# One stage for the projection, the group norm and the depthwise convolution of the wavelet bands

## The chip, the cores and the metric

The kernel runs on one core of a Trainium2 chip. The metric is the device time of one execution in microseconds (us); lower is better. The core has a matrix engine (TensorE, PE in the profile, with its weight loads as PEld), VectorE (DVE), ScalarE (ACT), GpSimd (POOL) and SyncE (SP, which here only issues transfers). Each engine works through its own queue in order; they meet through semaphores. SBUF (here the tile ARENA and its neighbours) is the on-chip memory, PSUM (PS, eight banks of 128 x 512 fp32) holds the results of matmuls.

## The reference, cut to what matters

The input is x of 4 x 128 x 64 x 64 in fp32, four images of 128 channels. Four layers run one after another: an attention block (L0), a transformer block (L1), a wavelet block (L2) and a convolution block with an 8 x 8 FFT filter (L3). The change is inside L2:

```
x1 = x[:, :, 0::2, 0::2]; x2 = x[:, :, 1::2, 0::2]; x3 = x[:, :, 0::2, 1::2]; x4 = x[:, :, 1::2, 1::2]
ll = (x1 + x2 + x3 + x4) * 0.5
lh = (-x1 - x2 + x3 + x4) * 0.5
hl = (-x1 + x2 - x3 + x4) * 0.5
hh = (x1 - x2 - x3 + x4) * 0.5
high = jnp.concatenate([lh, hl, hh], axis=1)                 # 384 channels of 32 x 32
# _sparse_attn(ll): softmax over the top half of the scores of 8 heads, then
out = jnp.einsum('bhnm,bhmd->bhnd', attn, v)                 # (1024 queries)
out = _conv1x1(out, proj_w)
ll_out = _group_norm(out, g, b, 32)
# _high_enhance(high):
y = conv_general_dilated(h, dw_w, ..., feature_group_count=C)  # depthwise, 3 x 3, padding SAME
y = silu(_group_norm(y, g1, b1, 32))
y = _group_norm(_conv1x1(y, pw_w), g2, b2, 32)
high_out = h + alpha[0] * y
x_rec = _iwt(ll + ll_out, high_out[:, :C], high_out[:, C:2 * C], high_out[:, 2 * C:])
out = x + 0.1 * x_rec                                        # then a feed-forward block on out
```

The two halves, attention on ll and convolution of the three high bands, depend on each other only at the inverse transform.

## The kernel before, in words

A hardware loop goes over the 4 images. Its body is cut into 18 stages. At the end of each stage every one of the four computing engines drains, adds one to a semaphore, and waits until all four have done so (`stage_end`, L278; its wait and drain show as L282). Work of two stages therefore never overlaps. The order inside a stage is written out by hand, one list for each engine. In every image the two stages of the change come after the long stage of the top-k attention (stage 12) and before the one of the pointwise convolution of the bands (stage 15).

The first of the two (stage 13), engine by engine:

- TensorE spreads the softmax sums over the channels with four matmuls (L654, banks 0 to 3), waits for the divided attention output `O2`, projects it (L658, banks 4 and 5), and sums the group statistics (`group_sums`, L650, bank 7).
- VectorE takes four reciprocals of the spread sums (L1506), multiplies `O2` by them (L1509), takes the statistics of the projection (`bn_stats`, L1513) and runs `group_norm` (L1473 to L1499): small operations with two waits, one for TensorE's group sums, one for ScalarE's square root (L952). Then it adds the normalised result `AO` to `LL` (L1517), zeroes the three padded band images `PAD` of 34 x 34 (L1519), forms four sums and differences of the quarters of the halved input, `TMPB` (L1523 to L1526), and the three bands in the inside of `PAD` (L1528 to L1530).
- ScalarE loads its table of functions and takes the square root (L952), writes `AO` from PSUM (L956), and copies the whole input at half scale into `XHB` (L958).
- GpSimd has nothing to do.

The second (stage 14): TensorE convolves bands 0 and 1, in two halves each, with nine diagonal weight matrices (L669, banks 0 to 3; a fp32 matmul shows as two records, so 36 matmuls are 72 records). VectorE convolves band 2 with nine taps of its own (L1537 for the first, L1539 for the others, a drain after each), takes the statistics of its own band (L1542) and of the four halves in PSUM (L1545), and runs `group_norm` for the three bands together; TensorE gives its group sums again by L650, in 18 records. ScalarE then applies SiLU (L964).

SyncE starts the load of the next image into `XIN` when VectorE releases it through `xin_free`, after L1513; it is wanted at the start of the next image.

Of the kernel before, what the change touches and what calls it, by code (L numbers as in the profile page):

```python
# [7 lines left out]
ALU = mybir.AluOpType  # L8
# [14 lines left out]
S2 = 32  # L23
# [60 lines left out]
def build(nc, x, weights, consts, out, nb=B):  # L84
    nc.disable_value_cache = True
    ctx = ExitStack()
    with ctx:
# [136 lines left out]
        def events(*names):  # L224
# [23 lines left out]
        gn_stats, gn_sums, gn_var, gn_sd, gn_ready = events("gn_stats", "gn_sums", "gn_var", "gn_sd", "gn_ready")  # L248
        o2_taken, o2_divided, o2_made, ao_done = events("o2_taken", "o2_divided", "o2_made", "ao_done")
        dw2_made, pw2_made, ho_made = events("dw2_made", "pw2_made", "ho_made")  # L250
        u1_made, u1_copied, u2_ready, u2_made, u2_copied, u3_ready = events(
            "u1_made", "u1_copied", "u2_ready", "u2_made", "u2_copied", "u3_ready")
        (xp_made,) = events("xp_made")
# [19 lines left out]
        LOWEST, RANGE = -0.25 - 2.0 ** -12, 0.5 + 2.0 ** -11  # L273

        block = ctx.enter_context(nc.Block())
        STAGES = 18

        def stage_end(eng, b, at):  # L278

# [28 lines left out]
        def _(pe):  # L308
# [123 lines left out]
            with pe.Fori(0, nb) as b:  # L432
# [218 lines left out]
                    last.then_inc(gn_sums, 1)  # L651

                for j in range(4):
                    mm(PS[:, j, :], k("zsel"), O2[:, j // 2, chunk(j % 2)], start=True, stop=True).then_inc(z2_spread, 1)  # L654
                pe.wait_ge(o2_divided, b + 1)
                for t in range(2):
                    for g in range(2):
                        last = mm(PS[:, 4 + t, :], w("proj2")[:, g * C:(g + 1) * C], O2[:, g, chunk(t)],  # L658
                                  start=(g == 0), stop=(g == 1))
                    last.then_inc(o2_made, 1)  # L660
                group_sums(0, 1, "g4")
                stage_end(pe, b, pe_at)

                for g in range(2):
                    for t in range(2):
                        for tap in range(9):
                            src = PAD[g].rearrange("p (y x) -> p y x", x=S2 + 2)[:, 16 * t + tap // 3:16 * t + tap // 3 + 16,
                                                                              tap % 3:tap % 3 + S2]
                            last = mm(PS[:, 2 * g + t, :].rearrange("p (y x) -> p y x", x=S2),  # L669
                                      DG[:, (9 * g + tap) * 128:(9 * g + tap + 1) * 128], src,  # L670
                                      start=(tap == 0), stop=(tap == 8))
                        last.then_inc(dw2_made, 1)
                group_sums(1, 3, "g12")
                stage_end(pe, b, pe_at)
                for o in range(3):
# [75 lines left out]
        def _(act):  # L751
# [49 lines left out]
            with act.Fori(0, nb) as b:  # L801
# [148 lines left out]
                def group_sd(g, tiles):  # L950
                    act.wait_ge(gn_var, b * 5 + (g + 1))
                    go(SDG[:, 0:tiles], VAR[:, 0:tiles], ACT.Sqrt, bias=EPS6).then_inc(gn_sd, 1)  # L952

                group_sd(0, 1)
                act.wait_ge(gn_ready, b * 5 + 1)
                go(AO.rearrange("p (t n) -> p t n", t=2), PS[:, 4:6, :], ACT.Identity,  # L956
                   bias=SH(0)[:, 0:1], scale=SC(0)[:, 0:1]).then_inc(ao_done, 1)
                go(XHB, X[:, :], ACT.Copy, scale=0.5).then_inc(xh2_made, 1)  # L958
                stage_end(act, b, act_at)
                group_sd(1, 3)  # L960
                act.wait_ge(gn_ready, b * 5 + 2)
                for g in range(3):
# [49 lines left out]
        def _(pool):  # L1012
# [9 lines left out]
            with pool.Fori(0, nb) as b:  # L1022
                stage_end(pool, b, pool_at)
                with pool.Fori(b * (NCH // 2), b * (NCH // 2) + NCH // 2) as u:
                    for s in range(1, STEPS - 1):
                        pool.wait_ge(L0.p_ready, u * STEPS + (s + 3))
                        if s == 1:
                            pool.wait_ge(L0.sum_used, u + 1)
                        else:
                            pool.wait_ge(L0.p_summed, u * L0_SUMS + (s + 2))  # L1030
                        pool.sem_inc(wait_passed, 1)
                        nc.gpsimd.tensor_tensor(PSUMS[0], P[0] if s == 1 else PSUMS[0], P[s % 4],  # L1032
                                                ALU.add).then_inc(L0.p_summed, 1)
                stage_end(pool, b, pool_at)
                stage_end(pool, b, pool_at)
                for n in range(4, 10):
                    if n in (4, 8):
                        base = b * (2 * NCH) + (n == 8) * NCH
                        for t in range(NCH):
                            pool.wait_ge(ln_xh, base + (t + 1))  # L1040
                            pool.sem_inc(wait_passed, 1)
                            nc.gpsimd.tensor_scalar(XLN[:, chunk(t)], XH[:, t % 2, :], w("ln1w" if n == 4 else "ln2w"),
                                                    w("ln1b" if n == 4 else "ln2b"), ALU.mult, ALU.add).then_inc(ln_out, 1)
                    if n == 5:
                        for h in range(H1):
                            nc.gpsimd.memset(KS[h][96:98, :], 1.0)
                    if n == 6:
                        with pool.Fori(b * (2 * NCH), b * (2 * NCH) + 2 * NCH) as u:
                            for j in range(L1_SUMS):
                                pool.wait_ge(L1.p_ready, u * STEPS + (2 * j + 4))  # L1050
                                if j == 0:
                                    pool.wait_ge(L1.sum_used, u * (L1_SUMS // 2) + 1)
                                if j >= 3:
                                    pool.wait_ge(L1.sum_used, u * (L1_SUMS // 2) + ((j - 3) // 2 + 2))
                                pool.sem_inc(wait_passed, 1)
                                nc.gpsimd.tensor_tensor(PSUMS[j % 3], P[2 * j % 4], P[(2 * j + 1) % 4],  # L1056
                                                        ALU.add).then_inc(L1.p_summed, 1)
                    stage_end(pool, b, pool_at)
                for n in range(10, STAGES + 1):
                    if n == 11:  # L1060
                        for m in range(2):
                            for i in range(2):
                                nc.gpsimd.memset(KS2[m][i][96:98, :], 1.0)
                        pool.drain()
                    if n == STAGES - 1:

                        for g in range(NCH):
                            if g >= 2:
                                pool.wait_ge(h3_made, b * NCH + (g - 1))
                                pool.sem_inc(wait_passed, 1)  # L1070
                            nc.gpsimd.tensor_copy(  # L1071
                                XP[:, g % 2, :].rearrange("p (q r c) -> p r q c", q=4, r=8),
                                X[:, chunk(g)].rearrange("p (r q c) -> p r q c", r=8, q=4)).then_inc(xp_made, 1)
                    stage_end(pool, b, pool_at)
# [3 lines left out]
        def _(dve):  # L1078
# [80 lines left out]
            with dve.Fori(0, nb) as b:  # L1159
# [341 lines left out]
                def stat(i, n):  # L1501
                    return BST[:, i * 6 * n:(i + 1) * 6 * n].rearrange("p (c six) -> p c six", six=6)

                for j in range(4):
                    dve.wait_ge(z2_spread, b * 4 + (j + 1))
                    v.reciprocal(RC2[:, j // 2, chunk(j % 2)], PS[:, j, :])  # L1506
                dve.drain()
                for g in range(2):
                    tt(O2[:, g, :], O2[:, g, :], RC2[:, g, :], ALU.mult)  # L1509
                dve.drain().then_inc(o2_divided, 1)  # L1510
                for t in range(2):
                    dve.wait_ge(o2_made, b * 2 + (t + 1))
                    v.bn_stats(BST[:, 6 * t:6 * t + 6], PS[:, 4 + t, :])  # L1513
                dve.drain().then_inc(xin_free, 1)
                group_norm(0, 1, lambda i: stat(i, 2), w("agn_g"), w("agn_b"))
                dve.wait_ge(ao_done, b + 1)
                tt(LL, LL, AO, ALU.add)  # L1517
                for g in range(3):
                    v.memset(PAD[g], 0.0)  # L1519
                dve.drain()  # L1520
                dve.wait_ge(xh2_made, b + 1)
                q00, q10, q01, q11 = quarter(XHB, 0, 0), quarter(XHB, 1, 0), quarter(XHB, 0, 1), quarter(XHB, 1, 1)
                tt(half(TMPB[0]), q00, q10, ALU.add)  # L1523
                tt(half(TMPB[1]), q01, q11, ALU.add)
                tt(half(TMPB[2]), q10, q00, ALU.subtract)
                tt(half(TMPB[3]), q11, q01, ALU.subtract)  # L1526
                dve.drain()
                tt(inner(0), half(TMPB[1]), half(TMPB[0]), ALU.subtract)  # L1528
                tt(inner(1), half(TMPB[2]), half(TMPB[3]), ALU.add)
                tt(inner(2), half(TMPB[3]), half(TMPB[2]), ALU.subtract)  # L1530
                stage_end(dve, b, dve_at)

                for tap in range(9):
                    src = PAD[2].rearrange("p (y x) -> p y x", x=S2 + 2)[:, tap // 3:tap // 3 + S2, tap % 3:tap % 3 + S2]
                    weight = w("he_dw")[:, 18 + tap:19 + tap]
                    if tap == 0:
# [1 line left out]
                    else:  # L1538
                        v.scalar_tensor_tensor(half(CONV), src, weight, half(CONV), ALU.mult, ALU.add)  # L1539
                    dve.drain()  # L1540
                for t in range(2):
                    v.bn_stats(BST[:, 6 * (4 + t):6 * (4 + t) + 6], CONV[:, chunk(t)])  # L1542
                for j in range(4):
# [216 lines left out]
```

## Time and profile before

| | us |
|---|---|
| median of three runs | 10952.1 (10947.43 to 10961.89) |
| profiled execution, its own time | 10954.38 |
| profiled execution, its span | 10952.7 |
| PE busy | 8064.1 (74%) |
| DVE busy | 7020.9 (64%) |
| ACT busy | 4947.2 (45%) |
| POOL busy | 3396.8 (31%) |

The span is the time from the first to the last instruction of the profiled execution. Busy time is the time in which an engine executes; waits, drains and semaphore operations are not in it. The granted clock of TensorE is given as a share of its full speed: 1.00 is 2.4 GHz and 0.50 is 1.2 GHz. The four images take nearly equal parts of the span; the rows are those of the first image, in which the two stages lie between 2446.6 and 2531.1 us.

### The profile page before, as it was taken

The page shows a single profiled execution, that of the slowest core. Times are in us where ns is not written, and L with a number is a line of the kernel's source. Part 1 is how long each engine was busy: PE and PEld are TensorE (multiplying, and loading weights), DVE is VectorE, ACT ScalarE, POOL GpSimd, SP SyncE. Part 2 cuts the span into 40 slices and gives each one's busy share as a digit, 9 for nine tenths or more (in the row PEclk, how much of TensorE's full clock was granted, in tenths as well). Part 3 has the DMA queues.
Part 4 walks back from the last instruction along what each step waited for, and adds up shares of the span by engine and source line. Part 5 has one row for each costly group of instructions (what it writes and reads, how often), then busy time and mean ns, then how long its engine had stood idle before and what let it go on. Part 6 is the DMA issues. An engine that isn't in the chain of part 4 may idle for free.

```text
span 10952.7 us, 138876 instructions
## 1 busy us (share of the span) xinstructions
PE 8064.1 (74%) x35464; PEld 2500.1 (23%) x35464; DVE 7020.9 (64%) x12024; ACT 4947.2 (45%) x6300; POOL 3396.8 (31%) x1535
## 2 busy tenths in 40 slices
PE   9989995337988999533798899953379889995336
PEld 3222221003322222100332222210033222221003
DVE  4367775884536777588453677758845367775884
ACT  2335554762233555476223355547522335554752
POOL 4634451000363445100036344510003634441000
PEclk8989997667798999766779899976677989997667
DMA  0010000000001000000000100000000010000000
GB/s 22 0 24 1 1 1 0 1 1 0 16 0 24 1 1 1 0 0 1 0 16 0 24 1 1 1 0 1 0 4 13 0 24 1 1 1 0 1 1 8
DMA packets 20484, 53.85 MB, mean 5 GB/s; under 512 B 6304, under 2 KB 6304, under 8 KB 18592
## 3 DMA queue, kind: packets, MB, share of 16 engines
q1 hardware_dynamic: 10656, 33.21, 1.0%
q10 hardware_dynamic: 9216, 12.60, 0.5%
q8 instruction: 370, 6.06, 0.2%
q14 instruction: 242, 1.98, 0.1%
HBM read 12.23 MB, written 8.39 MB: 2 GB/s over the span
## 4 chain that ended last, share of the span: by engine, by line
PE 58%; DVE 16%; issue 14%; ACT 4%; POOL 3%; DVEq 2%; ACTq 1%; DMA 1%; POOLq 0%; SPq 0%; PEldq 0%
PE PS L335 18%; PE PS L356 9%; PE PS L364 6%; DVE SM L1097 5%; PE PS L320 3%; POOL ARENA L1032 3%; PE PS L321 3%; ACT XIN L898 2%; PE PS L327 2%; PE PS L328 2%; PE PS L416 1%; DVE XIN L1363 1%; PE PS L736 1%; PE PS L669 1%; DVE ARENA L1370 1%
## 5 line engine op out<-in xcount | busy, mean ns | idle before, releaser
L1097 DVE TENSOR_REDUCE SM<-PS 128x1 f32<-128x512 f32 x5120 | 3399.7, 688 | 1580.1 <-PE PS L356 968.0
L761 ACT ACTIVATE ARENA<-PS 128x1024 f32<-128x1024 f32 x2560 | 2617.2, 1024 | 3257.1 <-PE PS L364 1957.7
L1056 POOL TENSOR_TENSOR ARENA<-ARENA 128x1024 f32<-128x1024 f32 x896 | 2113.7, 2359 | 2392.9 <-ACT ARENA L761 1850.8
L356 PE MATMUL PS<-ARENA 96*128 96x512 f16 x4096 | 1611.7, 405 | 331.4 <-DVE SM L1097 249.7
L335 PE MATMUL PS<-ARENA 128*32 128x512 f32 (+1 forms) x10240 | 1665.7, 616 | 67.4 <-ACT ARENA L761 61.3
L1032 POOL TENSOR_TENSOR ARENA<-ARENA 128x1024 f32<-128x1024 f32 x480 | 1128.8, 2352 | 1047.9 <-ACT ARENA L761 1024.3
L898 ACT ACTIVATE XIN<-ARENA 128x1024 f16<-128x1024 f32 x1056 | 1197.3, 1137 | 481.1 <-DVE ARENA L1375 403.5
L364 PE MATMUL PS<-ARENA 98*128 (+1 forms) x4096 | 1248.4, 387 | 7.2 <-DVE ARENA L1112 3.5
L1071 POOL COPY ARENA<-X 128x512 f32<-128x512 f32 x32 | 19.5, 615 | 3460.6 <-DVEq L282 3327.7
L356 PEld LDWEIGHTS PS<-ARENA 96*128 (+1 forms) x4096 | 376.5, 97 | 2175.4 <-issue 1798.2
L335 PE MATMUL PS<-ARENA,SM 128*32 128x512 f32 (+1 forms) x4736 | 646.2, 604 | 15.0 <-POOL ARENA L1032 15.0
L574 PE MATMUL PS<-ARENA,K 128*96 128x512 f32 x256 | 159.8, 785 | 649.2 <-DVE ARENA L1274 576.6
L1300 DVE TENSOR_SCALAR_CACHE_REDUCE ARENA<-ARENA 128x1024 f16<-128x1024 f32 x480 | 582.4, 1276 | 16.9 <-issue 16.9
L364 PEld LDWEIGHTS PS<-ARENA 98*128 98x128 f16 x4096 | 382.6, 98 | 493.6 <-issue 290.5
L601 PE MATMUL PS<-ARENA 98*128 98x512 f16 x512 | 204.6, 531 | 350.1 <-DVE ARENA L1280 209.9
L321 PE MATMUL PS<-ARENA 66*128 66x512 f16 x1024 | 454.7, 444 | 0.0
L320 PE MATMUL PS<-ARENA 128*128 128x512 f16 x1024 | 450.5, 440 | 4.3 <-DVEq L282 4.3
L610 PE MATMUL PS<-ARENA 128*32 128x512 f32 x1024 | 202.7, 877 | 302.5 <-DVE ARENA L1280 299.9
L335 PEld LDWEIGHTS PS<-ARENA 128*32 128x32 f32 (+1 forms) x10240 | 263.7, 114 | 634.5 <-issue 417.8
L327 PE MATMUL PS<-ARENA 128*128 (+1 forms) x1024 | 390.8, 382 | 3.5 <-DVE ARENA L1112 3.5
L328 PE MATMUL PS<-ARENA 66*128 (+1 forms) x1024 | 389.5, 380 | 0.0
L1280 DVE SCALAR_TENSOR_TENSOR ARENA<-PS,ARENA 128x1024 f32<-128x1024 f32 x256 | 297.0, 1218 | 52.8 <-ACT ARENA L925 50.7
(266 smaller groups left out, 8145.4 us busy)
## 6 DMA issues: line engine op xcount, KB each, us to landing
ARENA<-XIN SPq DMA_DIRECT2D x192, 64.0 KB, 2.1
ARENA<-XIN ACTq DMA_DIRECT2D x192, 64.0 KB, 2.1
XIN<-x_dram SPq DMA_DIRECT2D x4, 2048.0 KB, 12.8
out_dram<-X SPq DMA_DIRECT2D x4, 2048.0 KB, 8.2
W<-weights_dram SPq DMA_DIRECT2D x1, 2211.5 KB, 8.4
K<-consts_dram SPq DMA_DIRECT2D x1, 1536.0 KB, 11.6
```

The source lines that it names most:

```text
L320: mm(PS[:, t % 2, :], QA[:, rows], KA[:, chunk(m)], start=True, stop=False)
L321: return mm(PS[:, t % 2, :], QB[0:66, rows], KB[0:66, chunk(m)], start=False, stop=True)
L327: mm(o, KA[:, s * BLK:(s + 1) * BLK], QA[:, cols], start=True, stop=False)
L328: last = mm(o, KB[0:66, s * BLK:(s + 1) * BLK], QB[0:66, cols], start=False, stop=True)
L335: last = mm(PS[rows * i:rows * i + rows, bank, :], lhs, rhs, start=first, stop=last_one)
L356: return mm(PS[:, t % 2, :], QS[h][0:96, bass.ds(col + r * BLK, BLK)], KS[h][0:96, chunk(m)], start=True, stop=True)
L364: last = mm(PS[:, 2 + 2 * (s % 2) + i, :], KS[h][0:98, s * BLK:(s + 1) * BLK], QS[h][0:98, bass.ds(col, CH)], start=True, stop=True)
L761: go(P[s % 4].rearrange("p (i n) -> p i n", i=2), PS[:, 2 + 2 * (s % 2):4 + 2 * (s % 2), :], ACT.Exp, scale=scale).then_inc(L.p_ready, 1)
L898: go(JUNK[2 + counts[0] % 2], SROW[:, t, :], ACT.Sign, bias=point[:, t:t + 1], scale=factor, accum_out=CNT[:, t:t + 1]).then_inc(act_count ...
L1032: nc.gpsimd.tensor_tensor(PSUMS[0], P[0] if s == 1 else PSUMS[0], P[s % 4], ALU.add).then_inc(L0.p_summed, 1)
L1056: nc.gpsimd.tensor_tensor(PSUMS[j % 3], P[2 * j % 4], P[(2 * j + 1) % 4], ALU.add).then_inc(L1.p_summed, 1)
L1097: v.tensor_reduce(MX[:, t // 8, t % 8:t % 8 + 1], PS[:, t % 2, :], AX.X, ALU.max).then_inc(L.tile_free, 1)
```

## The change

The number of stages falls from 18 to 17: the two stages become one. In it:

- GpSimd zeroes `PAD` at the start of the stage, in place of VectorE (three memsets, `pad_zeroed`).
- ScalarE copies the halved input `XHB` first, ahead of the square root and `AO`.
- VectorE takes one reciprocal, makes the bands (four folds, a wait for `pad_zeroed` and one for its own last fold, three writes with one signal each, `pad_made`), and takes the other three reciprocals after them. It then divides, does the first four taps of band 2, takes the statistics of the projection, runs its group norm, does the last five taps, adds `AO` to `LL`, and goes on to the statistics of the convolution as before.
- TensorE spreads the sums into banks 4 to 7 instead of 0 to 3, convolves band 0 (both halves), projects, convolves the first half of band 1, gives the group sums of the projection, and convolves the second half of band 1.

```diff
-        STAGES = 18
+        STAGES = 17
@@ TensorE
                 for j in range(4):
-                    mm(PS[:, j, :], k("zsel"), O2[:, j // 2, chunk(j % 2)], start=True, stop=True).then_inc(z2_spread, 1)
+                    mm(PS[:, 4 + j, :], k("zsel"), O2[:, j // 2, chunk(j % 2)], start=True, stop=True).then_inc(z2_spread, 1)
+
+                def convolve(g, t):
+                    pe.wait_ge(pad_made, b * 3 + (g + 1))
+                    for tap in range(9):
...
+                    last.then_inc(dw2_made, 1)
+
+                convolve(0, 0)
+                convolve(0, 1)
                 pe.wait_ge(o2_divided, b + 1)
                 for t in range(2):
                     for g in range(2):
                         last = mm(PS[:, 4 + t, :], w("proj2")[:, g * C:(g + 1) * C], O2[:, g, chunk(t)],
                                   start=(g == 0), stop=(g == 1))
                     last.then_inc(o2_made, 1)
+                convolve(1, 0)
                 group_sums(0, 1, "g4")
-                stage_end(pe, b, pe_at)
-
-                for g in range(2):
-                    for t in range(2):
-                        for tap in range(9):
...
+                convolve(1, 1)
                 group_sums(1, 3, "g12")
                 stage_end(pe, b, pe_at)
@@ ScalarE
+                go(XHB, X[:, :], ACT.Copy, scale=0.5).then_inc(xh2_made, 1)
                 group_sd(0, 1)
                 act.wait_ge(gn_ready, b * 5 + 1)
                 go(AO.rearrange("p (t n) -> p t n", t=2), PS[:, 4:6, :], ACT.Identity,
                    bias=SH(0)[:, 0:1], scale=SC(0)[:, 0:1]).then_inc(ao_done, 1)
-                go(XHB, X[:, :], ACT.Copy, scale=0.5).then_inc(xh2_made, 1)
-                stage_end(act, b, act_at)
                 group_sd(1, 3)
@@ GpSimd
+                    if n == 13:
+                        for g in range(3):
+                            nc.gpsimd.memset(PAD[g], 0.0).then_inc(pad_zeroed, 1)
@@ VectorE
+                inverse(0)
                 dve.wait_ge(xh2_made, b + 1)
...
+                tt(half(TMPB[3]), q11, q01, ALU.subtract).then_inc(folded, 1)
+                dve.wait_ge(pad_zeroed, b * 3 + 3)
+                dve.wait_ge(folded, b + 1)
+                dve.sem_inc(wait_passed, 1)
+                tt(inner(0), half(TMPB[1]), half(TMPB[0]), ALU.subtract).then_inc(pad_made, 1)
+                tt(inner(1), half(TMPB[2]), half(TMPB[3]), ALU.add).then_inc(pad_made, 1)
+                tt(inner(2), half(TMPB[3]), half(TMPB[2]), ALU.subtract).then_inc(pad_made, 1)
+                for j in range(1, 4):
+                    inverse(j)
                 dve.drain()
+                for g in range(2):
+                    tt(O2[:, g, :], O2[:, g, :], RC2[:, g, :], ALU.mult)
+                dve.drain().then_inc(o2_divided, 1)
+
+                for tap in range(4):
+                    tap_of_third(tap)
+                for t in range(2):
+                    dve.wait_ge(o2_made, b * 2 + (t + 1))
+                    v.bn_stats(BST[:, 6 * t:6 * t + 6], PS[:, 4 + t, :])
+                dve.drain().then_inc(xin_free, 1)
+                group_norm(0, 1, lambda i: stat(i, 2), w("agn_g"), w("agn_b"))
+                for tap in range(4, 9):
+                    tap_of_third(tap)
+                dve.wait_ge(ao_done, b + 1)
+                tt(LL, LL, AO, ALU.add)
                 for t in range(2):
                     v.bn_stats(BST[:, 6 * (4 + t):6 * (4 + t) + 6], CONV[:, chunk(t)])
```

Here `inverse(j)` is one wait and one reciprocal from bank 4 + j, and `tap_of_third(tap)` is the body of the old loop over the nine taps, its drain included.

## Rows read from the trace of the kernel before

**Rows 1.** The head of the page: the span, and busy time of each engine.

```profile
span 10952.7 us, 138876 instructions
...
PE 8064.1 (74%) x35464; PEld 2500.1 (23%) x35464; DVE 7020.9 (64%) x12024; ACT 4947.2 (45%) x6300; POOL 3396.8 (31%) x1535
```

**Rows 2.** Busy time by stretch: stages 13 and 14 (start:end, length, engines, PEclk).

```profile
2446.59:2488.70 42.11, 11.64 (x18) 4.67 (x18) 30.88 (x30) 6.29 (x4) 0.00 (x0) 0.66 0.00 0
2488.70:2531.14 42.44, 34.77 (x90) 16.24 (x90) 16.92 (x28) 5.00 (x5) 0.00 (x0) 0.90 0.00 0
```

**Rows 3.** The chain of waits, in order of time: start us, us, what.

```profile
2464.22 5.52 PE PS L658 x8
...
2488.84 32.60 PE PS L669 x72
```

**Rows 4.** Timeline of both stages: start us, us, engine, line, operation, count, idle before.

```profile
2446.62 5.75 PE L654 MATMUL PS<-ARENA,K 128*128 128x512 f32 x8 [3.89 <-POOLq L282]
2446.65 1.28 ACT L952 ACT_TABLE_LOAD   x1 [1.34 <-POOLq L282]
...
2448.71 12.99 DVE L1506 RECIPROCAL ARENA<-PS 128x512 f32<-128x512 f32 x4 [2.28 <-PE PS L654]
...
2461.77 2.36 DVE L1509 TENSOR_TENSOR ARENA<-ARENA 128x1024 f32<-128x1024 f32 x2
...
2469.76 0.70 DVE L1513 BATCH_NORM_STATS2 SM<-PS 128x6 f32<-128x512 f32 x1 [1.02 <-PE PS L658]
...
2471.43 0.38 PE L650 MATMUL PS<-SM,K 128*128 128x2 f32 x2 [1.71 <-DVE SM L1480]
...
2474.21 1.21 ACT L956 ACTIVATE ARENA<-PS,SM 128x1024 f32<-128x1024 f32 x1 [1.40 <-DVEq L1499]
2475.31 3.61 ACT L958 ACTIVATE ARENA<-X 128x4096 f32<-128x4096 f32 x1
...
2476.86 1.02 DVE L1519 MEMSET ARENA<- 128x1156 f32 x1 [0.19 <-issue]
...
2480.45 1.22 DVE L1523 TENSOR_TENSOR ARENA<-ARENA 128x1024 f32<-128x1024 f32 x1
...
2485.16 1.23 DVE L1528 TENSOR_TENSOR ARENA<-ARENA 128x1024 f32<-128x1024 f32 x1
...
2488.97 0.75 DVE L1537 TENSOR_SCALAR ARENA<-ARENA,W 128x1024 f32<-128x1024 f32 x1 [0.31 <-POOLq L282]
2489.80 10.81 DVE L1539 SCALAR_TENSOR_TENSOR ARENA<-ARENA,W 128x1024 f32<-128x1024 f32 x8
...
2500.69 1.29 DVE L1542 BATCH_NORM_STATS2 SM<-ARENA 128x6 f32<-128x512 f32 x2
...
2521.47 0.70 DVE L1545 BATCH_NORM_STATS2 SM<-PS 128x6 f32<-128x512 f32 x1 [7.03 <-PE PS L669]
...
2523.19 2.17 PE L650 MATMUL PS<-SM,K 128*128 128x2 f32 x18 [1.76 <-DVE SM L1480]
...
2526.39 1.28 ACT L964 ACT_TABLE_LOAD   x1
...
2527.68 2.30 ACT L964 ACTIVATE ARENA<-PS,SM 128x1024 f32<-128x1024 f32 x2
```

**Rows 5.** TensorE alone by stretch: two gaps in its work.

```profile
2453.00:2464.00 11.00, 0.00 (x0) 0.71 0.00 0
...
2526.00:2527.00 1.00, 0.00 (x0) 0.50 0.00 0
```

**Rows 6.** Timeline of TensorE: group sums of the feed-forward block.

```profile
2594.24 1.01 PE L650 MATMUL PS<-SM,K 128*128 128x2 f32 x4 [2.63 <-DVE SM L1480]
```

**Rows 7.** GpSimd's groups: busy us, mean ns, idle before.

```profile
L1063 POOL MEMSET ARENA<- 2x1024 f16 x16 | 14.5, 947 | 153.1 <-DVEq L282 153.1
```

**Rows 8.** By line, duration ns min/median/max: GpSimd's adds in L0's attention.

```profile
L1032 POOL TENSOR_TENSOR ARENA<-ARENA x480: 2338/2348/2835, 141.4 to 8707.9; 128x1024 f32<-128x1024 f32 x160
```

**Rows 9.** By line: the four reciprocals of each image.

```profile
L1506 DVE RECIPROCAL ARENA<-PS x16: 3295/3296/3359, 2448.7 to 10664.1; 128x512 f32<-128x512 f32 x16
```

## What the change is expected to do to the time

> **What bounds the kernel now.** I read the head of the page first. TensorE is busy for 74% of the span and no other engine for more than 64% [rows 1], but an average says nothing about two stages that take 84.6 of some 2737 us for each image (the span by four). So the second view is the busy time by stretch. Stage 13 lasts 42.11 us: VectorE works in 30.88 of them and TensorE in 11.64. Stage 14 lasts 42.44 us: TensorE works in 34.77 and VectorE in 16.92 [rows 2]. The limits are opposite, GpSimd is idle in both, and each stage ends where all engines meet, so one's idle time can't be used by the other. The third view, the chain of waits, says what ends last: in stage 14 it is TensorE's convolution, one piece of 32.60 us; in stage 13 the projection has 5.52 us of it [rows 3], and the rest is mostly VectorE's queue. The timeline gives each piece [rows 4]. Everything outside these two stages stays as it is, so the gain is the time taken off the stretch from the start of stage 13, 2446.59, to the end of the last statistics on PSUM, 2521.47 + 0.70 = 2522.17: 75.6 us. What follows that point (group norm of the bands, SiLU) is the same work in the same order, with one exception below. I write times from 2446.59 as +x.
>
> **VectorE up to the bands.** The first reciprocal starts at +2.1, when TensorE's first spread sum is there, and takes 3.30 [rows 4, 9]: +5.4. The folds need `XHB`. ScalarE copies it now at the head of its queue: 3.61 us, with the table load of 1.28 ahead of it at worst [rows 4]: +5.0, so the reciprocal hides it, by 0.4 us. Four folds and the wait behind them took 2485.16 - 2480.45 = 4.7 us, and a band write 1.23 [rows 4]. The first band is there at +11.4 (0.1 us for the added waits in it), the third, two writes of 1.14 later, at +13.7.
>
> **The zeroing** is added on GpSimd and removed from VectorE (three of 1.02 us, [rows 4]). What waits behind `pad_zeroed` is the whole of VectorE's queue, and behind that TensorE's. It is wanted at about +10.1. No row shows GpSimd filling this shape. Its nearest row is its memset of 1024 columns, 0.947 us [rows 7]; by columns 1156 take 1.07, and three end at +3.3. The far end is its two-input add, 2.35 us for 1024 columns [rows 8], so 2.65 each and +8.0. It can't be under nothing. Both ends are before +10.1, so I take nought, and the margin is 2.1 us.
>
> **The reciprocals, the division and the first taps.** Three reciprocals at the pace of 12.99 for four (3.23 apart, 9.8) end at +23.5. The two products and their drain took 2464.22 - 2461.77 = 2.45 [rows 3, 4]: `o2_divided` at +25.9. Four taps: 0.83 for the first (2488.97 to 2489.80) and (2500.69 - 2489.80) / 8 = 1.36 for each other [rows 4], 4.9 us: +30.8.
>
> **TensorE.** It has spread the sums by +5.8, waits for the first band, and starts at +11.4. The two pieces of the chain both began after a pause: 72 records took 32.60 and 8 took 5.52, so 64 more cost 27.08, and I take 0.43 us each [rows 3]. What is above that pace is the start at half clock: 1.6 us for the one and 2.1 for the other; here I take 1.7, after a pause of 5.7 us. In the pause of 11 us after the spread sums the granted clock had a mean of 0.71 [rows 5], that is full for its first 4.6 us and half afterwards. Ends: 0 if it stays full, 2.7 if the start falls badly. Ahead of the group sums of the projection come three quarters of the convolution (54 records) and the projection (8): 62 x 0.43 = 26.7. `o2_divided` at +25.9 is in time, as two convolutions end at +28.6; the margin is 2.7. The second half of the projection is there after 44 records, at 11.4 + 1.7 + 18.9 = +32.0; the third convolution ends at +39.8, the group sums at +40.2 (0.38, [rows 4]).
>
> **VectorE's added wait.** Its statistics of the projection end at +32.7, and 0.97 us later (2470.46 to 2471.43, [rows 4]) it asks for the group sums, at +33.7. TensorE has just begun a convolution of 7.7 us. VectorE stands for 6.4 us, and behind it stand five taps, the addition to `LL` and all the statistics. This is the cost of the new order; it is in the sum. From the sums to `gn_ready` is 2474.21 - 2471.81 = 2.4: +42.6. Five taps, 6.8: +49.4. `AO` has been written beside them (1.21), the addition is one operation of 1.14: +50.5. Six statistics at 1.29 a pair [rows 4] come to 3.8: +54.3. TensorE's last convolution ended at +47.9, so now VectorE ends last, as against +75.6. Saved: 21.3 us.
>
> **The exception.** TensorE now pauses from +47.9 to +55, before the 18 records of the band group sums; before it paused 1.8 us and they took 2.17 [rows 4]. At 2526, less than 5 us after the convolution's end and with those sums in between, the clock was at half [rows 5], so after 7 us without work it should be. Four such records at half took 1.01, that is 0.25 each against 0.12 [rows 6]. Ends: 0, and 2.2 for a doubling. I take 2.0. Net: 19.3 us an image.
>
> **What costs nothing.** The other banks of the spread sums change no length. The load of `XIN` starts some 8 us later; it is next wanted an image's rest later, far beyond its own length. The lost barrier is in the sum, since I count through it. A cross-check: both stages have 47.8 us of VectorE's work [rows 2], less 3.1 of memset is 44.7. The merged stage would last 84.6 - 19.3 = 65.3, of which 9.0 (2522.17 to 2531.14) are the tail. It can't be much shorter than the work plus the 2.1 at the head, so no luck doubles the gain.
>
> **A rule weighed.** After a table load ScalarE's next activation started at 2527.68, 1.29 us after the load's own start [rows 4]. The Trainium skill, ScalarE: Activation LUTs, section What ACT_TABLE_LOAD costs, adds a drain of about 1.38 us to each load, 2.66 us in all. An estimate by that page puts `XHB` at +6.3 and the bands 0.9 us later, 3.7 us over four images. The trace disagrees for this kernel, and I go by the trace.
>
> **The sum.** Four images at 19.3 are 77 us. The profiled execution's own time is 10954.4 and its span 10952.7; less 77 these are 10877 and 10876. The median of the runs is 2.3 under that own time, so I forecast 10875 us.
>
> **The rivals.**
>
> 1. *GpSimd's zeroing meets the folds.* If each memset takes more than 5.4 / 3 = 1.8 us, it still runs while VectorE folds. GpSimd's adds show what a meeting can do: usually 2.35 us, at most 2.84, 21% longer [rows 8]. If the folds and writes (7 x 1.14) stretch by as much, that is 1.7 us an image: 10882. For: the margin over the fast end is finite. Against: the nearest row puts the end at +3.3, while VectorE is on a reciprocal that reads PSUM. By the GPSIMD Engine Reference of the Trainium skill, section Key points, GpSimd contends for SBUF with VectorE instructions of two SBUF inputs, which the folds are. Chance 0.07.
> 2. *The clock stays up.* If TensorE is at full clock at +11.4 and again for the group sums, 1.7 + 2.0 us more are saved, 23.0 an image: 10860. Rows 5 speak against it. Chance 0.07.
> 3. *Slower: TensorE convolves at half clock.* Its work now stands ahead of VectorE's group norm, so a slow convolution is paid in full: 0.43 us for each of the 62 records, 26.7 us against 19.3 saved: 7.4 x 4, 10982. It decides from 45 records at half. For: the stage begins with a short burst and a pause. Against: the convolution began after a pause before as well, and only its first few records were slow [rows 3]; it now runs 31 us without a break. Chance 0.03.
> 4. *The overlap doesn't come about*, because a wait that I place under cover (the zeroing, `o2_divided`) is late by 15 us or more: within 0.2% of before. Nothing in the rows has that size. Chance 0.02.
>
> The forecast, with its own range of 10862 to 10890 (17 to 22.5 us an image, from the ends of the clock terms and 0.5 us of signals), has 0.81. The range for 8 in 10 is wider, as shifted starts can move the granted clock in later stages, which no row bounds and the median's own spread of 14 us suggests: 10848 to 10903. A difference of over 0.2% (22 us) is what can be told from none: faster 0.95, same 0.02, slower 0.03.
>
> **What would show it.** In the changed profile: one stretch of 65 us in place of 84.6; the first convolution record at +11.4; GpSimd's three memsets of some 1.1 us; a wait of VectorE for TensorE of 6.4 us in the group norm of the projection; the last statistics at +54.3 with VectorE working into them and TensorE idle; the 18 records taking 4 us. A first band later than +12, a slow clock inside the convolution, or a longer stretch elsewhere would make it wrong.

## The result, and the profile after

The changed kernel takes 10879.5 us (median of four runs, 10877.98 to 10880.84), the kernel before, beside it, 10954.4 (10947.43 to 10961.89). The ratio is 0.9931 with a 95% interval of 0.9914 to 0.9949: 75 us, 0.7%, less. Forecast were 10875 us in a range of 10848 to 10903.

The head of the page after: the same busy times as in [rows 1], but for VectorE's memsets that went to GpSimd. The gain isn't less work.

```profile
span 10876.4 us, 138848 instructions
...
PE 8064.4 (74%) x35464; PEld 2508.7 (23%) x35464; DVE 7007.4 (64%) x12012; ACT 4951.6 (46%) x6300; POOL 3409.0 (31%) x1547
```

The merged stage, from its start to the first matmul of the next stage (start:end, length, then busy time and count of PE, PEld, DVE, ACT and POOL, and the granted clock):

```profile
2445.20:2509.91 64.71, 46.18 (x108) 22.07 (x109) 44.40 (x55) 11.41 (x9) 3.07 (x3) 0.84 0.00 0
```

In place of 42.11 + 42.44 us [rows 2] there are 64.7, with about the same work in them. I call this length the stretch: from the first matmul of the work in question (the two stages before, the merged one after) to the first matmul of the stage behind it. It is 84.7, 84.7, 84.6 and 84.6 us in the four images before and 64.7, 64.6, 64.6 and 64.7 after.

The timeline of the merged stage; its start is 2445.20, so 2456.75 is +11.5:

```profile
2445.21 3.62 ACT L959 ACTIVATE ARENA<-X 128x4096 f32<-128x4096 f32 x1 [1.29 <-DVEq L283]
2445.23 5.83 PE L655 MATMUL PS<-ARENA,K 128*128 128x512 f32 x8 [3.89 <-DVEq L283]
2445.24 3.07 POOL L1071 MEMSET ARENA<- 128x1156 f32 x3 [647.41 <-DVEq L283]
2447.31 3.36 DVE L1513 RECIPROCAL ARENA<-PS 128x512 f32<-128x512 f32 x1 [2.28 <-PE PS L655]
2448.85 1.28 ACT L957 ACT_TABLE_LOAD   x1
...
2456.75 17.23 PE L662 MATMUL PS<-ARENA,DG 128*128 128x512 f32 x36 [5.68 <-DVE ARENA L1525]
...
2473.82 3.60 PE L672 MATMUL PS<-ARENA,W 128*128 128x512 f32 x8
...
2477.25 7.89 PE L662 MATMUL PS<-ARENA,DG 128*128 128x512 f32 x18
...
2484.97 0.28 PE L651 MATMUL PS<-SM,K 128*128 128x2 f32 x2
2485.11 7.97 PE L662 MATMUL PS<-ARENA,DG 128*128 128x512 f32 x18
2485.29 0.16 DVE L1489 COPY SM<-PS 128x2 f32<-128x2 f32 x1 [6.23 <-PE PS L651]
...
2487.26 1.21 ACT L962 ACTIVATE ARENA<-PS,SM 128x1024 f32<-128x1024 f32 x1 [1.01 <-DVEq L1506]
...
2496.52 2.48 DVE L1559 BATCH_NORM_STATS2 SM<-PS 128x6 f32<-128x512 f32 x4
...
2500.02 4.00 PE L651 MATMUL PS<-SM,K 128*128 128x2 f32 x18 [6.93 <-DVE SM L1487]
```

The reader sees the convolution's 72 records in three pieces (L662), the projection between them (L672), and the two costs of the order: VectorE's 6.23 us at L1489, for group sums that TensorE gives only behind a convolution, and TensorE's 6.93 us before the 18 band records, which then take 4.00 us instead of the 2.17 in [rows 4]. The last statistics end at 2499.0, +53.8, against +75.6.

### The profile page after: what moved, and what is told of

Same layout as the page of the kernel before. It is cut to its first block, busy times and chain, and to the rows that moved or that the text cites. A ratio compares the mean times of both kernels' runs of the same rounds, so it can differ in the third digit from the quotient of the medians.

```text
span 10876.4 us, 138848 instructions
## 1 busy us (share of the span) xinstructions
PE 8064.4 (74%) x35464; PEld 2508.7 (23%) x35464; DVE 7007.4 (64%) x12012; ACT 4951.6 (46%) x6300; POOL 3409.0 (31%) x1547
## 4 chain that ended last, share of the span: by engine, by line
PE 59%; DVE 16%; issue 14%; ACT 4%; POOL 3%; DVEq 2%; ACTq 1%; DMA 1%; POOLq 0%; SPq 0%; PEldq 0%
PE PS L336 18%; PE PS L357 9%; PE PS L365 6%; DVE SM L1104 5%; PE PS L321 3%; POOL ARENA L1036 3%; PE PS L322 3%; ACT XIN L903 2%; PE PS L328 2%; PE PS L329 2%; PE PS L417 1%; DVE XIN L1370 1%; PE PS L741 1%; DVE ARENA L1377 1%; ACTq L842 1%
## 6 DMA issues: line engine op xcount, KB each, us to landing
K<-consts_dram SPq DMA_DIRECT2D x1, 1536.0 KB, 11.7
```

## The experiments

Two rulers are used: the stretch, which repeats to 0.1 us within a trace, and the time. All ratios are to the kernel before.

### The barrier put back

Everything of the change stays but the overlap: bands first, zeroing on GpSimd, `XHB` first. All four convolutions and all nine taps stand behind the barrier.

```diff
-        STAGES = 17
+        STAGES = 18
@@ TensorE, ScalarE, VectorE, between group norm and convolution
+                stage_end(...)
```

> Changed kernel, but with the barrier back between the group norm of the projection and the convolutions (18 stages): bands first, zeroing on GpSimd, input copied first, and all nine taps and all four convolutions behind the barrier. My theory: the gain of the change is overlap; what is left here is VectorE's three memsets gone (3.6 us an image from first start to the operation behind them), so the stretch from the stage's start to the next stage's first matmul is 81.0 us against 84.7 before and 64.7 in the changed kernel, and the time is 10940 us. Rival (most of the gain is the shorter serial list of VectorE, not the overlap): at or below 10915 us.

Measured: 10948.3 us, ratio 1.0000 (0.9990 to 1.0009), stretch 84.4. No gain at all: the change is its overlap. The serial list did get shorter, as from its first matmul to that of the convolution stage it takes 39.3 us and not 42.2, but the stretch kept only 0.3. TensorE's matmuls in this kernel, with the pause ahead of each in brackets:

```profile
2467.18 6.45 PE L670 MATMUL PS<-ARENA,W 128*128 128x512 f32 x8 [20.18 <-DVEq L1535]
...
2480.51 34.08 PE L662 MATMUL PS<-ARENA,DG 128*128 128x512 f32 x72 [4.79 <-POOLq L283]
2516.35 3.32 PE L651 MATMUL PS<-SM,K 128*128 128x2 f32 x18 [1.76 <-DVE SM L1489]
```

The same records took 5.52 and 32.60 us [rows 3] and 2.17 [rows 4]: 0.9, 1.5 and 1.2 us more, 3.6 in all, for a later rise and an earlier fall of the granted clock. My 81.0 left that out; this expectation missed.

### The zeroing back on VectorE

```diff
                 inverse(0)
+                for g in range(3):
+                    v.memset(PAD[g], 0.0).then_inc(pad_zeroed, 1)
```

> Changed kernel, but VectorE zeroes the padded bands itself, between its first reciprocal and the folds. My theory: the start of TensorE's convolution sets the end of everything behind it up to the band sums, so 3.3 to 3.6 us of memsets ahead of it are paid in full: stretch 68.2 us in place of 64.7, time 10893 us. Rival (VectorE stands 6.2 us for TensorE later on, so it has the 3.6 us to spare): 10879 us.

Measured: 10905.9 us, ratio 0.9962 (0.9948 to 0.9976), stretch 69.9 (5.2 more). The rival falls: VectorE's later wait is no slack, since it is a wait for TensorE, whose start is what came late. That start went from +11.5 to +15.2, the 3.6 us expected; the first 36 records then took 18.73 us, 1.5 more than in the changed kernel, again the clock. The expectation had left that out and was 1.7 us of stretch and 13 us of time too low.

### The zeroing done three times

```diff
                     if n == 13:
+                        for n_fill in range(2):
+                            for g in range(3):
+                                nc.gpsimd.memset(PAD[g], 0.0)
+                            pool.drain()
```

> Changed kernel, but GpSimd zeroes the three padded bands three times over, so that its writes last to about +9.5 from the stage's start instead of +3.1 and lie beside all of VectorE's folds (+5.5 to +10.1). My theory: nothing changes, since the folds don't wait for it and aren't slowed: folds 1.22 us each, 1.14 apart, first convolution record at +11.5, stretch 64.7 us. Rival (the folds, with two SBUF inputs, contend with GpSimd for SBUF): folds about 20% longer and the memsets longer than 1.07 us, the first record at +12.5 or later, stretch 65.7 us or more.

Measured in a single execution: stretch 64.6, time 10856.4. From its timeline:

```profile
2446.34 1.22 DVE L1522 TENSOR_TENSOR ARENA<-ARENA 128x1024 f32<-128x1024 f32 x1
2447.26 3.06 POOL L1075 MEMSET ARENA<- 128x1156 f32 x3
2447.49 1.22 DVE L1523 TENSOR_TENSOR ARENA<-ARENA 128x1024 f32<-128x1024 f32 x1
```

The last three memsets lie wholly beside folds, and neither is slower: 3.06 us for three, 1.22 for a fold. The first rival of the prediction falls. The rule of the Trainium skill (GPSIMD Engine Reference, Key points) speaks of contention with VectorE instructions of two SBUF inputs; for a memset, which reads nothing, this trace shows none.

### The pauses of TensorE, one by one

Four kernels move or fill them. First, the group sums ahead of the third convolution:

```diff
-                convolve(1, 0)
                 group_sums(0, 1, "g4")
+                convolve(1, 0)
```

> Changed kernel, but TensorE gives the group sums of the projection ahead of the third convolution. My theory: in the changed kernel VectorE stands 6.2 us for those sums behind the convolution, and five taps and all statistics stand behind VectorE; TensorE then pauses 7 us and gives the 18 records of the band sums at half clock (4.0 us). With the sums first, TensorE pauses about 1.7 us between projection and sums, the convolutions end at +49.7 from the stage's start, the last statistics at +50.5 instead of +53.8, and the band sums take 2.2 us: about 5.2 us an image less, 10859 us. Rival (the wait for the sums is not on the path, since TensorE's own total sets the end): the same time as the changed kernel, 10879 us, or a little more through the pause.

Measured: 10865.7 us, ratio 0.9918 (0.9902 to 0.9935), stretch 61.3. VectorE's wait is on the path, as my theory has it, but 1.8 us of the expected 5.2 are missing:

```profile
2477.16 0.38 PE L651 MATMUL PS<-SM,K 128*128 128x2 f32 x2 [1.71 <-DVE SM L1487]
2477.40 17.39 PE L662 MATMUL PS<-ARENA,DG 128*128 128x512 f32 x36
```

36 records at full clock are some 15.6 us (twice 7.8). After a pause of only 1.71 us they took 17.39. So the sums were put inside the convolution, where TensorE has work until they are asked for:

```diff
+                        if tap == sums_after:
+                            group_sums(0, 1, "g4")
...
-                convolve(1, 0)
-                group_sums(0, 1, "g4")
+                convolve(1, 0, sums_after=2)
```

> Changed kernel, but the group sums of the projection are given after the third of the nine taps of the third convolution. With the sums ahead of that convolution, TensorE's pause of 1.7 us between projection and sums was followed by a start at half clock (36 records in 17.39 us instead of about 15.5). My theory (pause and clock are one cost, and both go when TensorE has work until the sums are asked for): the two convolutions and the sums take 16 us, the last statistics end at +49, the 18 band records take 2.2 us, stretch about 58 us against 61.3 and 64.7, time about 10852 us. Rival (the half clock came from something else than the pause): stretch 59.6 us or more.

Measured: 10828.3 us, ratio 0.9891 (0.9875 to 0.9908), stretch 57.6. Every part of it can be read:

```profile
2470.18 2.74 PE L662 MATMUL PS<-ARENA,DG 128*128 128x512 f32 x6
2472.76 0.28 PE L651 MATMUL PS<-SM,K 128*128 128x2 f32 x2
2472.89 13.12 PE L662 MATMUL PS<-ARENA,DG 128*128 128x512 f32 x30
2487.80 2.17 PE L651 MATMUL PS<-SM,K 128*128 128x2 f32 x18 [1.78 <-DVE SM L1488]
```

No pause, no slow records, and the 18 band records are back at 2.17. TensorE's work now ends 1.8 us ahead of them, as in the kernel before; the fill at the end, below, shows that such a pause alone doesn't decide it.

Filling the pause at the start with useless matmuls into a bank that the convolution overwrites:

> Changed kernel, plus six matmuls of 512 columns between the spread sums and the first convolution (+5.8 to +11), whose result is overwritten by the convolution. My theory: the 36 records of the first two convolutions take 17.23 us in the changed kernel because the clock is at half for the first ones; with the pause filled they take 15.6, and all that follows is earlier by 1.6: stretch 63.0 us, time about 10873 us. Rival (VectorE sets the end, so an earlier TensorE brings nothing): 64.7 us.

Measured: 10868.4 us, ratio 0.9921 (0.9904 to 0.9938), stretch 63.2; the 36 records took 15.72. The half clock at the start is on the path, 1.5 us an image. The same at the end, ahead of the band sums:

> Changed kernel, plus six matmuls of 512 columns into a bank that nobody reads, between TensorE's last convolution and the band sums (their results are not used). They fill 5.2 us of its pause of 7 us. My theory: the 18 records take 4.0 us in the changed kernel because the granted clock has fallen; here they take 2.2, the stretch falls from 64.7 to about 62.9 us, and the time is about 10872 us. Rival (the 18 records are slow for another reason, such as their place behind the convolution): still 4.0 us, 10879 us.

Measured: 10873.9 us, ratio 0.9928 (0.9911 to 0.9944), stretch 64.0; the 18 records took 3.39, not 2.2. The filling ended 1.8 us ahead of them, and the clock fell while they ran (0.73 in the us from 2503, 0.50 after). So the slow records are the clock's doing, but only a third of the gain came. The length of the pause doesn't settle it: behind pauses of 1.76 to 1.78 us the 18 records took 2.17 us in the kernel before and with the sums inside, 3.32 with the barrier back and 3.39 here.

Last, the bands ahead of all reciprocals, with the sums inside:

> As the kernel with the sums inside the third convolution, and VectorE makes the bands ahead of all four reciprocals, so that only ScalarE's copy (3.6 us) stands ahead of the folds. My theory: the first record comes at +9.6 instead of +11.5, the division still ends ahead of the projection (+26 against +27), stretch about 56 us, time about 10844 us. Rival (the division, later relative to TensorE, now holds the projection, so that the gain is eaten): 58 us.

Measured: 10855.6 us, ratio 0.9917 (0.9900 to 0.9933), stretch 58.0. The rival holds: TensorE starts 1.8 us earlier, and the reciprocals end 1.5 us later, so that the projection now waits for the division. VectorE's list sets the end. The time is 27 us above that of the kernel with the sums inside, for 0.3 us of stretch an image: nearly all of it lies outside the stretches, 6 us in the filter stage of the next section (56.2 us in each image instead of 54.7).

### What lies outside the stretch

The stretch of the kernel with the sums inside accounts for 28 us against the changed kernel, but its median was 51 below. Both again on one chip, with a third that also fills the start:

> The changed kernel itself, next to the two below. The stretch of the merged stage is the same in every trace (64.6 to 64.7 us), so it is again 64.7 here. What lies outside of the four stretches was 10617.8 us in its first trace and 10596.4 us in that of the kernel with the zeroing done three times. My theory: the part outside varies by some 20 us from one execution to the next, by TensorE's granted clock in stages that the change doesn't touch (the stage of the filter takes either 54.7 or 56.2 us, the start of an image either 52.6 or 55.2), so single times of this kernel lie between 10855 and 10881. Rival (the part outside belongs to the program): all times within 3 us of 10879.

> The kernel with the sums inside the third convolution, again, beside the changed kernel on one chip. Four stretches are 28 us shorter (57.6 against 64.7), so it is 28 us faster than the changed kernel, give or take 10 for the clock outside; its first median, 10828 against 10880, was 51 us below. Rival: the difference of 51 us is its own and comes again.

> The same with TensorE's pause ahead of the first convolution filled by six matmuls whose result is overwritten. In the kernel without them VectorE still waits 0.5 us for the projection and 1.1 us for the group sums; with the convolution at full clock from its first record both waits go: stretch 56.2 us against 57.6, 5 to 6 us faster in all. Rival (VectorE's own work is now the whole stretch): 57.6.

Measured: the changed kernel 10868.4 us (10863.8 to 10884.8; ratio 0.9931, 0.9918 to 0.9945), the one with the sums inside 10836.9 (0.9900, 0.9885 to 0.9916), 31.5 less, near the 28 of the stretches. The stretches are 64.6 and 57.6 again. Single times of the changed kernel spread over 21 us, a little beyond what I expected, so the close agreement of its first four tells little of its spread.

The third is the surprise: 10900.7 us (10876.0 to 10910.8; ratio 0.9960, 0.9946 to 0.9974), with the shortest stretch of all, 56.5. It was expected 5 to 6 us faster than the one with the sums inside, and is 64 slower. What it won it lost tenfold in the filter stage of L3, 100 us behind. TensorE there, from the stage's first matmul, in parts of 18 us (start:end, length, PE busy and count, granted clock). Before:

```profile
2634.50:2652.50 18.00, 18.00 (x48) 0.50 0.01 1
2652.50:2670.50 18.00, 18.00 (x78) 0.82 0.00 1
```

After:

```profile
2612.90:2630.90 18.00, 18.00 (x48) 0.50 0.00 0
2630.90:2648.90 18.00, 18.00 (x71) 0.73 0.00 1
```

The kernel with sums inside and filled start:

```profile
2598.40:2616.40 18.00, 18.00 (x48) 0.50 0.00 0
2616.40:2634.40 18.00, 18.00 (x53) 0.50 0.00 1
2634.40:2652.40 18.00, 18.00 (x65) 0.69 0.00 0
...
2634.40:2640.20 5.80, 5.80 (x18) 0.50 0.00 0
```

The work is the same and TensorE always has a record in flight, but the clock rises about 24 us into the stage in the first, in steps from there in the second, and in the third only after 42 us (2640.2), again in steps; the 36 us of the expectation below are too few. From this stage's first matmul to the next's, an image takes 54.7 us in the first, 56.2 in the second (54.7 in its last image) and 67.2 in the third. One run was to tell the moment at which the stage begins from the added matmuls: the same kernel with 1.2 us of pure delay.

```diff
                 tt(LL, LL, AO, ALU.add)
+                v.memset(ARENA[:, 48 * 256:48 * 256 + PADN], 0.0)
```

> The kernel with the sums inside the third convolution and the filled pause, plus one memset of 1156 columns on VectorE behind the addition to LL, into a tile that is free there: pure delay. The filled kernel had the shortest stretch (56.4 us) and was slow all the same, since the stage of the filter, 100 us behind, took 67.2 us in place of 54.7: TensorE's granted clock stayed at half for 36 us of it instead of 24. My theory: that stage's clock depends on when it starts against the clock's own rhythm, so a delay of 1.2 us an image moves it: stretch 57.6 us, filter stage back to 54.7 or 56.2, time 10835 to 10850, which is 50 us faster for 5 us more of work. Rival (the added matmuls themselves, by the load they put on TensorE, hold the clock down later): filter stage 67 us again, 10905 us.

Measured: 10845.5 us (10834.7 to 10850.8; ratio 0.9901, 0.9884 to 0.9918), stretch 57.6, filter stage 54.7 in each image:

```profile
2606.20:2624.20 18.00, 18.00 (x48) 0.50 0.00 0
2624.20:2642.20 18.00, 18.00 (x79) 0.82 0.00 1
```

Five us more of work made the kernel 55 us faster (the two ran in different series; their ratios differ as much, 0.9960 and 0.9901), and the filter stage has 50 of them. The added matmuls are all still there, so they alone are not the cause.

What goes with the length of the stage can be read from the traces: the moment at which the granted clock fell to half, some 9.5 us ahead of the stage's first matmul, about when TensorE begins its last two records in front of the stage. This is the us from 10 to 9 ahead of it in the first image with the filled start (stage 67.2 us), with the zeroing on VectorE (56.5), before (54.7) and in the changed kernel (56.2); a granted clock of 0.81 in it means full for 0.62 us and then half:

```profile
2588.40:2589.40 1.00, 0.46 (x2) 0.81 0.00 0
...
2612.30:2613.30 1.00, 0.49 (x2) 0.74 0.00 0
...
2624.50:2625.50 1.00, 0.48 (x2) 0.70 0.00 0
...
2602.89:2603.89 1.00, 0.50 (x2) 0.65 0.00 0
```

In all 14 traces, four images each, the fall came 9.33 to 9.36 us ahead where the stage took 67.2 us, 9.52 to 9.53 ahead where it took 56.5, 9.55 to 9.70 ahead where it took 54.7, and 9.69 to 9.78 ahead where it took 56.2. So a shift of 0.2 us goes with 12.5 us of stage. That is an order in the traces and no experiment: only one run moved the stage on purpose, and why the positions differ so stays open.

## Why the prediction was right, and where it was off

- **What bounds it.** Two stages with opposite limits, kept apart by a barrier: shown, since with the barrier back and all else changed the gain is nil.
- **VectorE up to the bands.** Forecast +11.4, measured +11.5. ScalarE loaded its table behind the copy, not ahead of it, so `XHB` was there at +3.6 and its margin was 1.8 us rather than 0.4.
- **The zeroing.** Three memsets in 3.07 us (forecast 3.3). As nought it was right, even with the far end tried.
- **TensorE.** 36 records in 17.23 us, that is 15.5 and 1.7 of slow start, as forecast. The third convolution ended at +39.9 (forecast +39.8).
- **The added wait.** 6.23 us, forecast 6.4; that it was on the path is shown by its removal.
- **From the sums to `gn_ready`.** 2.0 us, not 2.4. In the timeline of before, the group norm has a gap of 0.46 us ahead of L1492 in which nothing was waited for, and it did not come again; the sums themselves were there 0.15 us earlier than forecast. Behind `gn_ready` VectorE took 11.7 us, as forecast. This gives +53.8 in place of +54.3.
- **The exception.** 4.00 us for the 18 records, 1.8 more than before; forecast 2.0.
- **The sum.** The stretch fell by 20.0 us an image, 80 in all, forecast 19.3 and 77. The span fell by 76.3 only. The step that missed is the sentence that everything outside the two stages stays as it is; it got 3.7 us longer. The filter stage took 1.5 us more in the first three images of the first trace. The start of an image, up to the first matmul of its second stage, took 55.2 us instead of 52.6 in the third and fourth, where before it did so in the first alone. The rest took some 3.5 us less. The errors of 3 us inside and 4 us outside had opposite signs, so that the total looks better than its parts; that is luck. In the second series of runs the filter stage was back at 54.7 us in all four images, and the median was 10868.
- **The rivals.** Contention for SBUF: tried and absent. Clock that stays up: it did not. A half clock that makes the kernel slower: not in the convolution, where I put it, but the size of it, 12.5 us an image, appeared in a stage I had not looked at, in a variant and not in this change. I gave clock effects outside only as the width of the range, and they can be as large as what the edit brings. An overlap that doesn't come about: it came, with one stretch of 64.7 us.
- **Slips in the working.** The narrow range doesn't fit its own ends: 17 us saved an image give 10884, and 10890 would be 15.5. The 31 us without a break are the convolution's records alone; with projection and sums between them TensorE was busy from +11.5 to +47.9, 36 us. Neither changes the forecast, and 10879.5 lies inside either range.

## What to carry to other kernels

Where two neighbouring stages are bound by different engines and have a barrier between them, put them in one list and read the gain from the timeline, engine by engine, with every wait of one queue for another in it; shortening the serial list alone may bring nothing. In an in-order queue put a tiny result that others wait for inside a long piece of work, at the point at which it is asked for: 28 us here, more than a third of the whole change again. And judge a change of some 0.1% by the length of its own stretch in the trace, then look whether stages far behind changed their clock.

The kernel with the sums inside the third convolution is the best of this study: 10828 and 10837 us in two series, ratios 0.9891 (0.9875 to 0.9908) and 0.9900 (0.9885 to 0.9916).

## What the runs showed of the hardware

- The clock can stay at half beside a TensorE that always has a record in flight, for 24 to 42 us of the same work. Which of them it was went with the moment of the clock's fall ahead of the stage, 9.33 to 9.78 us before its first matmul. The Trainium skill (TensorE: Matmul & The Clock Gate, section What's actually happening) has the half rate as the resting state, which activity lifts. The convolution agrees (17.23 us against 15.72 with the pause filled). The filter stage differs: TensorE shows 18.00 us of activity in 18.00, twice in a row, and the granted clock stays at 0.50.
- Behind a pause of 1.71 us in front of the third convolution the granted clock was at 1.00 for another us, then at 0.50 for 3.3 us, and the 36 records took 17.39 us instead of 15.6. As short a pause doesn't always do it: see the 18 records of 2.17 us behind 1.78.
- A delay of 1.2 us an image saved 12.5 us an image elsewhere.
- ScalarE's table load of 1.28 us stood ahead of the square root in both kernels. Once the copy came first, it ran without a load ahead of it (2445.21), and the load followed it (2448.85).
